# Projections in a PSUM bank of their own, scores by query halves, softmax sums inverted during attention

## The chip, the cores and the metric

One core of a Trainium2 chip runs the whole kernel in one launch. The metric is the device time in microseconds. The kernel before took 1734.54 us (median of three runs, 1734.32 to 1734.67). The engines are named as in the profile: PE (TensorE; PEld is its weight load), DVE (VectorE), ACT (ScalarE), POOL (GpSimd) and SP (SyncE, which here issues most DMAs).

## The reference

One decoder layer for four sequences of 1024 rows of 256 features, everything in f32:

```python
x = layernorm(x + self_attention(x))      # 16 heads of 16, a 32-wide rotary part shared by all heads,
                                          # low-rank keys and values (128), causal softmax, W_o
x = layernorm(x + cross_attention(x))     # one head of 256, 77 context rows, a boolean mask:
                                          # where(mask, -1e9, scores)
x = layernorm(x + moe(x))                 # 8 experts, two per row, silu gate
```

In the self-attention a score is `(q.k + q_rope.k_rope) / sqrt(48)`; the weights are the causal softmax of a row, and the output is the weighted sum of values.

## The kernel before, in words

The kernel has three stages. **Attention** runs over 16 *groups* G: sequence b = G // 4, and four heads each (`NG` groups per sequence). Matmuls take f32 operands that are split into a high and a low part, so a projection is three products. Each group is worked on twice. The *first scores* (`s1_unit`, 24 units of two matmuls, line 791) are made only to find each row's maximum, which DVE takes (`maxima`, line 1304); the maxima are turned (`turn_maxima`, item `t`, line 798), negated and placed by a DMA as row 96 of the query tile `qs` (`place_maxima`). The *second scores* (`s2_unit`, lines 863 and 864) are made transposed, keys on partitions, with the maximum already subtracted; ACT takes their exponential (line 1137), POOL zeroes the upper triangle of the diagonal blocks (line 484), and `pv_step` (line 879) multiplies them with the values and a column of ones, so that the output carries the sum of the weights as a seventeenth row.

A group has 12 steps (key tile j, query half c), `S2_STEPS`, in order of j, and 48 second-score units, which alternate between PSUM banks 4 and 5. Banks 6 and 7 hold the outputs of the two query halves; `copy_out` copies both at once when the group is done.

Between the second-score units stand *side items*, at unit numbers that `side_of` spreads by estimated costs (`COST`, `unit_cost`) between units 1 and 37: the first scores of the next group, its `t`, and in the first three sequences the projections of the next one, x (transposes), c, q, k, r (rotary), v, for each half of the rows. The first four units of the group after next come at units 43 to 46. All side items share two slots of two PSUM banks (`SLOT`, `take_slot`): an item waits until its slot's last item has been read. For a projection this means ACT's copy of the high part (`side_high`) and DVE's subtraction for the low part (`side_low`), which DVE does after the side item that follows.

SP issues the DMAs in an order written out by hand (`scores_period`): q and k parts go to DRAM scratch and come back by heads (`load_heads`, `load_klow`), the rotary rows are spread over the four heads (`place_rope`). A half of the next-but-one group's heads is loaded at second-score unit 32 (`FREED`), the other at the group's end.

**Phase two** runs in eight passes H (a half sequence each): it loads the saved outputs `ar` and their sums `den`, spread over the 16 rows of a head (`load_out`); DVE inverts the sums (`invert`, a reciprocal of 128x1024), POOL multiplies (`normalise`), ACT rounds (`att_high`), POOL subtracts (`att_low`), PE multiplies with W_o and adds x (`attn_out`). Then come layernorm (POOL makes the power -1/2, `power`), the transposes (`turn_x1`), cross scores (`xscores`, line 980), mask and softmax (`mask_factors` on POOL, four instructions; `xsoftmax` on DVE), values, layernorm, expert logits, in every second pass the choice of experts (`choose`, `counts`, `place`), and the rows' scatter by indirect DMAs on POOL (`scatter`, 8 for each of its calls).

**The expert stage** works through 72 blocks of 128 rows, and a last layernorm follows.

## Time and profile before

| | us |
|---|---|
| median of three runs | 1734.54 |
| profiled execution | 1734.5 |
| its span | 1732.4 |
| PE / DVE / ACT / POOL busy | 1391.6 / 804.1 / 651.2 / 393.9 |

The span is what lies between the first and the last instruction; 2.1 us lie around it. A busy share is an average over stages that are bound by different things, so stages are read by themselves. "PEclk" is the granted clock of TensorE as a share of full speed: 1.0 is 2.4 GHz, 0.5 is 1.2 GHz, and a number between is a mixture of the two levels in time. A busy PE at 0.5 does half the work.

### The profile page before, as it was taken

The numbers are of one execution on the slowest core, as the hardware profiler recorded it, in microseconds if no ns is written. First come the engines' busy times: TensorE is split into PE (matmuls) and PEld (weight loads), VectorE is DVE, ScalarE is ACT, GpSimd is POOL, SyncE is SP. The second block draws the span as 40 slices with busy tenths as digits, with TensorE's granted clock in tenths as the row PEclk, the third lists the DMA queues.
The fourth block names the chain that finished last, engine by engine and source line by source line (L and its number), as shares of the span: only waits on it lengthen the run. The fifth ranks groups of instructions, "written<-read, shape, count | busy, mean of one in ns | idle before, by whom it ended". The sixth has DMA issues, their size and how long they took to land.

```text
span 1732.4 us, 22349 instructions
## 1 busy us (share of the span) xinstructions
PE 1391.6 (80%) x6940; PEld 981.7 (57%) x6941; DVE 804.1 (46%) x2066; ACT 651.2 (38%) x1283; POOL 393.9 (23%) x567
## 2 busy tenths in 40 slices
PE   4788888889988888898999357665518999999990
PEld 3455555555554555555554147554416888888880
DVE  3564454445454355554652157845472333333335
ACT  2124445434444344354555213222243333333333
POOL 2101111102121011011111144454461222222224
PEclk9678899879989789998999766566558999999995
DMA  5924125621434441256320254320151111111118
GB/s 173 188 55 99 32 79 98 129 72 31 86 80 88 90 98 19 79 98 123 49 50 25 73 156 121 112 94 25 52 186 53 49 49 52 52 49 49 52 40 294
DMA packets 96316, 147.11 MB, mean 85 GB/s; under 512 B 15504, under 2 KB 50320, under 8 KB 96080
## 3 DMA queue, kind: packets, MB, share of 16 engines
q1 hardware_dynamic: 83632, 120.71, 29.6%
q0 software_dynamic: 6864, 20.01, 3.3%
q10 hardware_dynamic: 5744, 5.43, 1.0%
q8 instruction: 42, 0.69, 0.2%
q14 instruction: 34, 0.28, 0.1%
HBM read 77.62 MB, written 49.36 MB: 73 GB/s over the span
## 4 chain that ended last, share of the span: by engine, by line
PE 62%; DVE 14%; DMA 6%; POOL 5%; ACT 4%; issue 4%; SPq 3%; ACTq 0%; DVEq 0%; POOLq 0%
PE ps L1075 12%; PE ps L879 9%; PE ps L791 9%; PE ps L863 9%; PE ps L1062 7%; PE ps L864 6%; PE ps L758 4%; DMA kas<-kbs_rs 4%; DVE ps L1304 4%; DVE den L1364 3%; POOL xs L535 2%; ACT pT L1137 2%; PE ps L1083 2%; SPq L612 1%; PE ps L1045 1%
## 5 line engine op out<-in xcount | busy, mean ns | idle before, releaser
L1304 DVE CUSTOM_DVE_ANT_0 ps<-ps,tri_w 128x896 f32<-128x896 f32 (+7 forms) x512 | 379.9, 781 | 384.1 <-PE ps L791 382.5
L1137 ACT ACTIVATE pT<-ps 128x512 f32<-128x512 f32 (+3 forms) x768 | 361.8, 491 | 501.5 <-PE ps L864 497.1
L863 PE MATMUL ps<-qs,kas 97*128 97x512 f32 (+2 forms) x768 | 315.9, 414 | 26.0 <-ACT pT L1137 24.0
L791 PE MATMUL ps<-kas,qs 96*128 96x512 f32 (+2 forms) x768 | 244.7, 405 | 67.1 <-DMA kas<-kbs_rs 21.5
L484 POOL TENSOR_SCALAR_AFFINE_SELECT pT<-pT 128x256 f32<-128x256 f32 x256 | 109.7, 428 | 763.2 <-ACT pT L1137 763.1
L864 PE MATMUL ps<-qs,kbs_rs 96*128 96x512 f32 (+2 forms) x768 | 279.5, 365 | 0.0
L863 PEld LDWEIGHTS ps<-qs,kas 97*128 97x128 f32 x768 | 152.4, 198 | 195.0 <-ACT pT L1137 96.5
L791 PEld LDWEIGHTS ps<-kas,qs 96*128 96x128 f32 x768 | 147.0, 215 | 118.1 <-DVE nmax L1304 27.9
L879 PE MATMUL ps<-pT,vaug 128*17 128x512 f32 (+3 forms) x1536 | 171.9, 572 | 0.3 <-POOL pT L484 0.3
L864 PEld LDWEIGHTS ps<-qs,kbs_rs 96*128 96x128 f32 x768 | 155.1, 202 | 6.6
L1062 PE MATMUL ps<-w2s,hidT 128*128 x576 | 136.1, 379 | 0.8 <-ACT hidT L1247 0.8
L1075 PE MATMUL ps<-w13h,xbh 128*128 x288 | 120.7, 419 | 0.1
L1062 PEld LDWEIGHTS ps<-w2s,hidT 128*128 128x128 f32 x576 | 109.1, 190 | 18.6 <-issue 1.0
L1247 ACT ACTIVATE hidT<-ps 128x512 f32<-128x512 f32 x72 | 43.2, 599 | 189.5 <-PE ps L1083 189.5
L1075 PE MATMUL ps<-w13h,xbl 128*128 x288 | 114.1, 396 | 0.0
L1075 PE MATMUL ps<-w13l,xbh 128*128 x288 | 114.0, 396 | 0.0
L1557 DVE TENSOR_TENSOR hid<-ps,sil 128x512 f32<-128x512 f32 x72 | 49.8, 692 | 135.9 <-PE ps L1075 135.9
L1364 DVE RECIPROCAL den<-den 128x1024 f32<-128x1024 f32 x8 | 52.4, 6553 | 70.4 <-DMA den<-scr_o 70.4
L879 PEld LDWEIGHTS ps<-pT,vaug 128*17 128x17 f32 x1536 | 38.0, 105 | 73.5 <-issue 51.7
L459 POOL TENSOR_TENSOR mark<-nhalf 128x1 f32<-128x1 f32 x76 | 14.3, 188 | 284.0 <-DVE yb L1567 272.7
L564 POOL DMA_INDIRECT sums<-yb,ib x72 | 71.1, 987 | 33.2 <-issue 32.4
L1304 DVE DVE_READ_ACCUMULATOR2_ANT nmax<- 128x1 f32 x512 | 72.4, 141 | 0.1
(184 smaller groups left out, 1744.2 us busy)
## 6 DMA issues: line engine op xcount, KB each, us to landing
xb<-xs SPq DMA_DIRECT2D x72, 129.0 KB, 2.1
scr_q<-stg SPq DMA_DIRECT2D x16, 512.0 KB, 2.9
scr_k<-stg SPq DMA_DIRECT2D x16, 512.0 KB, 4.7
qs<-scr_q SPq DMA_DIRECT2D x64, 128.0 KB, 3.5
kas<-scr_k SPq DMA_DIRECT2D x64, 128.0 KB, 4.4
qs<-kbs_rs SPq DMA_DIRECT2D x32, 256.0 KB, 5.6
kas<-kbs_rs SPq DMA_DIRECT2D x32, 256.0 KB, 6.7
kbs_rs<-scr_k SPq DMA_DIRECT2D x64, 128.0 KB, 5.5
```

Source lines behind the costliest of these rows:

```text
L484: pool.affine_select(pT[:, U % DEEP_P, h:h + 2, 0:P], pT[:, U % DEEP_P, h:h + 2, 0:P], pattern=[[0, 2], [1, P]], compare_op=ALU.is_ge, fil ...
L564: pool.indirect_dma_start(out=sums[:, :], out_offset=bass.IndirectOffsetOnAxis(ib[:, d, :], 0), in_=yb[:, d, :], in_offset=None).then_inc( ...
L758: ins = pe.matmul(outp, a, w, start=first and n == 0, stop=n == len(terms) - 1)
L791: ins = pe.matmul(ps[:, slot + bank, 0:n_k], qs[0:KROWS, G % 2, h, i * P:(i + 1) * P], kas[0:KROWS, G % 2, h, k0:k0 + n_k], start=True, st ...
L863: pe.matmul(o, kas[:, G % 2, h, j * P:(j + 1) * P], qs[:, G % 2, h, w0:q1], start=True, stop=False)
L864: pe.matmul(o, kbs[:, h, j * P:(j + 1) * P], qs[0:KROWS, G % 2, h, w0:q1], start=False, stop=True).then_inc(s_s2, 1)
L879: ins = pe.matmul(ps[h * 32:h * 32 + HD + 1, 6 + c, q0 - c * HALF:HALF], vaug[:, b % 2, j, g * HG + h, :], pT[:, U % DEEP_P, h, 0:q1 - q0] ...
L1062: ins = pe.matmul(ps[:, 7, 0:D], hidT[:, p, c, :], wide(w2s, e, c), start=c == 0, stop=c == F // P - 1)
L1075: ins = pe.matmul(ps[:, bank + p, :], a[:, p, c, :], wide(w, e, part, c), start=k == 0, stop=k == len(terms) - 1)
L1137: act.activation(pT[:, U % DEEP_P, h, 0:q1 - q0], ps[:, 4 + n % 2, q0 - w0:q1 - w0], ACT.Exp, scale=ATT_SCALE).then_inc(s_exp, 1)
L1304: ins = dve.tensor_tensor_reduce(own_scores, own_scores, tri_w[:, T - n_k:T], 1.0, CAUSAL, ALU.add, ALU.max, col)
L1364: dve.reciprocal(den[:, H % 2, :, :], den[:, H % 2, :, :]).then_inc(s_rec, 1)
```

## The change

1. **Steps and outputs.** `S2_STEPS` runs through the first query half (four key tiles, all on the diagonal), then through the second (eight). Both halves accumulate in bank 6, one after the other; `copy_out` runs twice a group.
2. **Side items.** A projection is cut into units of one bank, and all units take bank 7 (first scores and `t` keep the two slots in banks 0 to 3). First-score units are placed at fixed unit numbers: 4 to 7 from unit 1, 8 to 23 from unit 12, `t` at 41; projection units are spread evenly from unit 2 (five or six units apart in the first three groups of a sequence). v1 moves to the fourth group. Before attention the projections go round six banks.
3. **Loads.** The first query half is loaded at unit 16, the first key half at unit 32 as before.
4. **Sums.** The sums go to DRAM (`scr_d`), come back as 128x32 (`gather_sums`, 16 KB), DVE inverts them right after the `t` of the group two later (`invert_sums`), SP saves them (`scr_r`), and `load_out` spreads the inverses. The last two groups are inverted in phase two.
5. **Phase two.** `normalise` and `att_low` move from POOL to DVE. `mask_factors` goes: DVE adds the bias row, then copies a constant over the masked places (`copy_predicated`). `scatter` is cut in two, with `power` between.

```diff
-S2_STEPS = [(j, c) for j in range(NT) for c in range(2) if c == 1 or j < NT // 2]
+S2_STEPS = [(j, 0) for j in range(NT // 2)] + [(j, 1) for j in range(NT)]
-FREED = 8 * HG
+Q_FREED = NT // 2 * HG
+K_FREED = NT * HG
-PROJ_IN = (("x0", "c0", "q0", "k0"), ("r0", "v0", "x1", "c1"), ("q1", "k1", "r1", "v1"), ())
+PROJ_IN = (("x0", "c0", "q0", "k0"), ("r0", "v0", "x1", "c1"), ("q1", "k1", "r1"), ("v1",))
+FIRST_AT, SECOND_AT, TURN_AT, AHEAD_AT = 1, 12, 41, 43
+N_RING = 6
+        for n in range(AHEAD, SECOND):
+            placed.append((FIRST_AT + (n - AHEAD) * (SECOND_AT - FIRST_AT) // (SECOND - AHEAD), ("s", G + 1, n)))
+        for n in range(SECOND, N_S1):
+            placed.append((SECOND_AT + (n - SECOND) * (TURN_AT - SECOND_AT) // (N_S1 - SECOND), ("s", G + 1, n)))
+        placed.append((TURN_AT, ("t", G + 1, 0)))
+            placed += [(2 + m * (TURN_AT - 5) // len(extra), it) for m, it in enumerate(extra)]
-SLOT = [m % 3 if m < N_FIRST else (m - N_FIRST) % 2 for m in range(len(ITEMS))]
+    if m < N_FIRST:
+        return m % N_RING
+    return (ORDINAL[m] - 1) % 2 * 2 if KIND[ITEMS[m][0]] == "max" else 7
...
+                def gather_sums(G):
+                    sp.wait_ge(s_ds[G % 2], (G // 2 + 1) * 16)
+                    if G >= 2:
+                        sp.wait_ge(s_rds[G % 2], G // 2 * 16)
+                    sp.dma_start(rd[:, G % 2, :], scr_d[G].rearrange("h (s n) -> (h s) n", n=HG * T // P)).then_inc(s_dl[G % 2], 16)
+                def save_inverses(G):
+                    sp.wait_ge(s_rd[G % 2], G // 2 + 1)
+                    sp.dma_start(scr_r[G].rearrange("h (s n) -> (h s) n", n=HG * T // P), rd[:, G % 2, :]).then_inc(s_rds[G % 2], 16)
...
                     if G >= 1:
                         save_heads_out(G - 1)
+                    if G >= 2:
+                        save_inverses(G - 2)
...
+                    sp.wait_ge(s_s2, G * N_S2 + Q_FREED)
                     if G + 2 < NGB:
-                        load_heads(G + 2, 0)
+                        load_heads(G + 2, 0, 0)
+                    saves(G, Q_FREED - 4, K_FREED - 4)
+                    sp.wait_ge(s_s2, G * N_S2 + K_FREED)
+                    if G + 2 < NGB:
+                        load_heads(G + 2, 0, 1)
                     if G + 1 < NGB:
                         load_klow(G + 1, 0)
+                    saves(G, K_FREED - 4, N_S2)
...
+                    if G >= 1:
+                        gather_sums(G - 1)
                     if G + 1 < NGB:
                         place_maxima(G + 1)
...
                 for H in range(NH2):
                     load_out(H)
+                    if H == 2:
+                        gather_sums(NGB - 1)
+                    if H == 3:
+                        save_inverses(NGB - 1)
...
-                    if u == 0 and G > 0:
-                        pe.wait_ge(s_oT, G)
+                    if j == 0 and U > 0:
+                        pe.wait_ge(s_oT, 2 * G + c)
...
+                            if u == 1 and h == 0 and G >= 1:
+                                copy_out(G - 1, 1)
+                            if u == LAST_C0 + 2 and h == 0:
+                                copy_out(G, 0)
...
+                    if G >= 2:
+                        invert_sums(G - 2)
+                def invert_sums(G):
+                    dve.wait_ge(s_dl[G % 2], (G // 2 + 1) * 16)
+                    dve.reciprocal(rd[:, G % 2, :], rd[:, G % 2, :]).then_inc(s_rd[G % 2], 1)
...
-                def invert(H):
+                def normalise(H):
                     dve.wait_ge(s_ar[H % 2], 64 * (H // 2 + 1))
                     dve.wait_ge(s_den[H % 2], 64 * (H // 2 + 1))
-                    dve.reciprocal(den[:, H % 2, :, :], den[:, H % 2, :, :]).then_inc(s_rec, 1)
+                    dve.tensor_tensor(ar[:, H % 2, :, :], ar[:, H % 2, :, :], den[:, H % 2, :, :], ALU.mult).then_inc(s_att, 1)
...
-                invert(0)
-                invert(1)
+                invert_sums(NGB - 2)
+                normalise(0)
+                att_low(0)
                 x1_stats(0)
+                normalise(1)
                 shift(0, 0)
+                att_low(1)
...
                     if H + 2 < NH2:
-                        invert(H + 2)
+                        normalise(H + 2)
                     if H >= 1:
                         logits_read(H - 1)
                     if H >= 2 and H % 2 == 0:
                         choose(H // 2 - 1)
+                    if H + 2 < NH2:
+                        att_low(H + 2)
+                    if H == 1:
+                        invert_sums(NGB - 1)
                     if H < NH2:
                         x2_stats(H)
...
                 for H in range(NH2 + 1):
+                    b, t0 = (H - 3) // 2, (H - 3) % 2 * HB
                     if H >= 1:
                         power(1, H - 1)
+                    if H >= 3:
+                        scatter(b, range(t0, t0 + 2))
                     if H + 1 < NH2:
                         power(0, H + 1)
-                    if H + 2 < NH2:
-                        normalise(H + 2)
-                        att_low(H + 2)
-                        mask_factors(H + 2)
                     if H >= 3:
-                        scatter((H - 3) // 2, (H - 3) % 2)
+                        scatter(b, range(t0 + 2, t0 + HB))
```

## Rows read from the trace of the kernel before

**Rows 1.** Windows by stage: us, busy (count) of five engines, PEclk, DMA share, GB/s.

```profile
99.90:971.70 871.80, 777.60 (x4114) 473.74 (x4115) 417.32 (x1009) 403.49 (x819) 123.83 (x262) 0.91 0.34 71
971.70:1304.00 332.30, 168.93 (x760) 149.69 (x760) 189.03 (x513) 87.65 (x129) 149.40 (x132) 0.59 0.35 107
```

**Rows 2.** Windows of attention: sequences 0 to 2 (four groups each), then groups 5, 13.

```profile
99.90:330.80 230.90, 204.06 (x1055) 126.94 (x1054) 115.16 (x277) 102.43 (x206) 32.17 (x65) 0.89 0.33 70
330.80:567.90 237.10, 208.23 (x1071) 127.74 (x1071) 115.17 (x275) 103.62 (x208) 32.55 (x66) 0.88 0.38 81
567.90:802.40 234.50, 207.53 (x1072) 127.71 (x1071) 114.98 (x275) 103.84 (x208) 32.56 (x66) 0.88 0.37 79
397.50:453.00 55.50, 49.91 (x279) 31.46 (x278) 30.40 (x73) 26.58 (x53) 9.59 (x17) 0.94 0.26 48
848.40:891.80 43.40, 41.90 (x243) 25.07 (x242) 24.51 (x66) 23.65 (x49) 6.54 (x16) 0.96 0.30 50
```

**Rows 3.** First-score matmuls grouped: busy, mean ns | idle before, what ended it.

```profile
L791 PE MATMUL ps<-kas,qs 96*128 96x512 f32 (+2 forms) x768 | 244.7, 405 | 67.1 <-DMA kas<-kbs_rs 21.5 <-DVE stg L1278 14.5 <-DVE xTl L1272 9.4
```

**Rows 4.** Windows of phase two: its start, then passes 0 to 6.

```profile
971.70:1018.64 46.94, 9.02 (x49) 7.69 (x49) 17.19 (x12) 5.98 (x8) 13.20 (x9) 0.61 0.44 128
1018.64:1042.50 23.86, 14.61 (x69) 12.95 (x69) 15.50 (x30) 4.96 (x8) 7.54 (x8) 0.64 0.59 174
1042.50:1066.34 23.84, 18.77 (x92) 16.86 (x93) 17.39 (x33) 7.95 (x13) 9.96 (x9) 0.64 0.48 135
1066.34:1097.00 30.66, 19.68 (x97) 17.76 (x97) 21.82 (x62) 9.89 (x15) 14.44 (x13) 0.61 0.41 114
1097.00:1120.86 23.86, 19.22 (x93) 17.06 (x93) 21.26 (x61) 7.96 (x13) 5.28 (x4) 0.64 0.37 123
1120.86:1158.53 37.67, 22.50 (x96) 20.18 (x97) 19.79 (x59) 9.89 (x15) 24.20 (x24) 0.59 0.29 88
1158.53:1193.00 34.47, 22.21 (x94) 19.54 (x94) 22.21 (x63) 7.84 (x13) 12.78 (x11) 0.60 0.08 28
1193.00:1228.68 35.68, 22.30 (x97) 19.98 (x97) 10.38 (x61) 8.83 (x14) 21.01 (x24) 0.60 0.17 59
```

**Rows 5.** Groups by line of the work that is removed, moved or its like.

```profile
L1364 DVE RECIPROCAL den<-den 128x1024 f32<-128x1024 f32 x8 | 52.4, 6553 | 70.4 <-DMA den<-scr_o 70.4
L535 POOL DMA_INDIRECT xs<-x2b,slots x32 | 35.1, 1098 | 9.8 <-issue 9.8
L472 POOL TENSOR_TENSOR kbs_rs<-rt,kbs_rs 32x1024 fp32r<-32x1024 f32 x8 | 18.8, 2355 | 59.0 <-ACT kbs_rs L1114 58.5 <-POOL pT L484 0.5
L520 POOL TENSOR_TENSOR attl<-ar,atth 128x1024 fp32r<-128x1024 f32 x8 | 18.8, 2348 | 11.2 <-ACT atth L1152 11.2
L1543 DVE TENSOR_TENSOR w13l<-w13l,w13h 128x1024 fp32r<-128x1024 f32 x16 | 18.3, 1218 | 0.0
```

**Rows 6.** Timeline: start us, length, instruction, [idle before]; start of phase two, then pass 1.

```profile
1001.70 6.55 DVE L1364 RECIPROCAL den<-den 128x1024 f32<-128x1024 f32 x1 [5.93 <-DMA den<-scr_o]
...
1013.57 1.93 ACT L1157 ACTIVATE x<-ps,nb,rstd 128x256 f32<-128x256 f32 x4 [14.29 <-DVE nb L1389]
...
1060.48 1.91 PE L950 MATMUL ps<-idf,x 128*128 128x128 f32 x8
1064.32 1.06 ACT L1152 ACTIVATE atth<-ar 128x1024 fp32r<-128x1024 f32 x1 [6.93 <-POOL ar L516]
1065.28 1.01 ACT L1175 ACTIVATE x1T<-ps 128x1024 f32<-128x1024 f32 x1
```

**Rows 7.** Timeline of POOL in pass 4: last of eight indirect DMAs, then the power.

```profile
1135.23 0.96 POOL L535 DMA_INDIRECT xs<-x2b,slots  x1 [0.30 <-issue]
1136.21 1.06 POOL L525 TENSOR_TENSOR rstd<-ve,nhalf 128x4 f32<-128x4 f32 x1
```

**Rows 8.** DMA issues: count, KB each, median us from issue to landing.

```profile
z<-sums ACTq DMA_DIRECT2D x8, 512.0 KB, 14.7
qs<-nmaxT SPq DMA_DIRECT2D x16, 16.0 KB, 2.2
```

More of the change, by code:

```diff
@@ L659, in scores_period @@
                     sp.wait_ge(s_s2, (G + 1) * N_S2)
-                    if G + 2 < NGB:
-                        load_heads(G + 2, 1)
+                    for which in range(2):
+                        if G + 2 < NGB:
+                            load_heads(G + 2, 1, which)
                     if G + 1 < NGB:
@@ L814, in proj @@
                         rows = xa2 if (b, h) == (0, 1) else xa
-                        for c in range(2):
-                            for t in range(HB):
-                                ins = pe.transpose(ps[:, slot + c, t * P:(t + 1) * P], rows[:, t, c * P:(c + 1) * P], idf[:, :])
+                        for t in range(HB):
+                            ins = pe.transpose(ps[:, bank, t * P:(t + 1) * P], rows[:, t, o * P:(o + 1) * P], idf[:, :])
                     elif name == "c":
@@ L821, in proj @@
                             terms += parts(*wsl(W_KV + c * DC, DC), xh[:, c, :], xl[:, c, :])
-                        ins = products(ps[:, slot, :], terms)
+                        ins = products(ps[:, bank, :], terms)
                     elif name == "q":
-                        for o in range(2):
-                            terms = []
-                            for c in range(2):
-                                terms += parts(*wsl(W_Q + c * D + o * P, P), xh[:, c, :], xl[:, c, :])
-                            ins = products(ps[:, slot + o, :], terms)
+                        terms = []
+                        for c in range(2):
+                            terms += parts(*wsl(W_Q + c * D + o * P, P), xh[:, c, :], xl[:, c, :])
+                        ins = products(ps[:, bank, :], terms)
                     elif name == "k":
-                        for o in range(2):
-                            ins = products(ps[:, slot + o, :], parts(*wsl(W_KU + o * P, P), ch[:, :], cl[:, :]))
-                    elif name == "r":
+                        ins = products(ps[:, bank, :], parts(*wsl(W_KU + o * P, P), ch[:, :], cl[:, :]))
+                    elif name == "r" and o == 0:
                         terms = []
@@ L835, in proj @@
                             terms += parts(*wsl(W_QR + c * 2 * DR, 2 * DR), xh[:, c, :], xl[:, c, :])
-                        products(ps[0:2 * DR, slot, :], terms)
-                        ins = products(ps[0:2 * DR, slot + 1, :], parts(*wsl(W_KR, 2 * DR), ch[:, :], cl[:, :]))
+                        ins = products(ps[0:2 * DR, bank, :], terms)
+                    elif name == "r":
+                        ins = products(ps[0:2 * DR, bank, :], parts(*wsl(W_KR, 2 * DR), ch[:, :], cl[:, :]))
                     else:
                         vh, vl = wsl(W_VU, D)
-                        for t in range(HB):
-                            tok = slice(t * P, (t + 1) * P)
-                            ins = products(ps[:, slot + t // 2, t % 2 * D:(t % 2 + 1) * D],
+                        for t in range(2):
+                            tok = slice((2 * o + t) * P, (2 * o + t + 1) * P)
+                            ins = products(ps[:, bank, t * D:(t + 1) * D],
                                            [(ch[:, tok], vh), (cl[:, tok], vh), (ch[:, tok], vl)])
@@ L1098, in side_high @@
                     elif name == "c":
-                        act.activation(ck_parts(b, h)[0][:, :], ps[:, slot, :], ACT.Copy).then_inc(s_ph, 1)
+                        act.activation(ck_parts(b, h)[0][:, :], ps[:, bank, :], ACT.Copy).then_inc(s_ph, 1)
                     elif name in "qk":
                         s, n = "qk".index(name), b * 2 + h
-                        if n >= 1:
+                        if n >= 1 and o == 0:
                             act.wait_ge(s_stg[s], 32 * n)
                             if name == "q":
-                                act.wait_ge(s_rs, n)
@@ L1266, in side_low @@
                 def side_low(m):
-                    name, b, h = ITEMS[m]
-                    slot = 2 * SLOT[m]
+                    name, b, h, o = ITEMS[m]
+                    bank = BANK[m]
                     dve.wait_ge(s_ph, ORDINAL[m])
```

305 lines of the change are left out of this document (139 added, 166 removed).

## Prediction

> **What bounds the kernel now.** I read the windows by stage first, then attention by sequences and groups, then phase two by passes, and only then groups of lines and the timeline, since one busy share over the span says nothing of four different stages. Attention takes 871.8 of the span's 1732.4 us and has PE busy for 777.6 of it at a granted clock of 0.91; phase two takes 332.3 us with PE busy for half of it and the clock at 0.59 [rows 1]. The expert stage and the end are not touched.
>
> In attention PE is the bound, but not at its peak. Busy time multiplied by the clock gives its work in full-speed microseconds: 204.06 x 0.89 = 181.6 in sequence 0, 208.23 x 0.88 = 183.2 and 207.53 x 0.88 = 182.6 in the next two [rows 2]. Divided by the stretch this is a yield of 0.787, 0.773 and 0.779. Group 13, with no projections and nothing late, yields 41.90 x 0.96 / 43.40 = 0.927; the best group with projections, group 5, yields 49.91 x 0.94 / 55.50 = 0.845 [rows 2]. So the loss sits where projections and loads are. PE idles for 26.8, 28.9 and 27.0 us in the three sequences, 82.7 in all (stretch less busy); ahead of the first scores alone it idles for 67.1 us, named for the heads' loads (21.5) and for DVE's subtractions, which keep a slot from the first scores (14.5 and 9.4 for the two largest) [rows 3]. The rest of the loss is half clock.
>
> In phase two a chain over four engines is the bound. Passes 0 to 3 take 23.86, 23.84, 30.66 and 23.86 us; pass 2 is longer by the choice of experts, and passes 4 to 6 take 37.67, 34.47 and 35.68 [rows 4]. Pass 1 shows the first cause: PE's transposes end at 1062.39, but ACT copies them only at 1065.28, as its `att_high` before them waits for DVE's reciprocal and POOL's product [rows 6]. Pass 4 shows the second: the power that the layernorm waits for starts at 1136.21, right behind the eighth indirect DMA on POOL [rows 7].
>
> **The change part by part.**
>
> *Projections in bank 7, first scores spread, steps by halves, loads split.* No PE work goes or comes. What can go is idle time and half clock. A projection unit now waits only for the unit before it in bank 7, five or six second-score units earlier; by group 13's pace (43.40 / 48 = 0.9 us a unit [rows 2]) that is 4.5 us, for one copy, the maximum that DVE takes in between and one subtraction. First scores no longer wait for a subtraction. The stretches with heads' loads: at the group's end nothing comes sooner, but the first score that needs that half moves from unit 9 to 12, some 2.7 us; the query half at unit 16 takes half of the bytes from unit 32. For the three sequences I take a yield of 0.87, between group 5 and group 13, nearer to group 5 because projections stay: 181.6 / 0.87 = 208.7, 183.2 / 0.87 = 210.6, 182.6 / 0.87 = 209.9, against 230.9, 237.1 and 234.5: **73 us less**. The bounds: no gain at the yield of now (0), and 112 us at group 13's 0.927; at group 5's 0.845 it is 55.
>
> New waits of attention, each taken at nothing. PE's first product of the second half waits for ACT's copy of the first, which stands on ACT behind the exponential of unit 20 while the product comes after unit 27: seven units cover it; uncovered it is half of a 1.01 us copy [rows 6] a group, 8 us. The maxima's `t` comes five units later, so their DMA, 2.2 us [rows 8], has seven units, some 6 us; uncovered it is 2.2 x 15 = 33 us. DVE's small reciprocal is 6.55 x 32 / 1024 = 0.2 us [rows 5] a group, beside PE; its wait for the gathered sums is the rival below. SP gets three small issues a group and stands idle at its waits for the second scores. Before attention the rotary low parts on POOL (2.36 us [rows 5]) go in two pieces that overlap ACT and DVE: 1.2 us for each half, **2 us**; bounds 0 and 5.
>
> *Phase two.* The eight reciprocals of 6.55 us go; products and subtractions go from 2.35 us on POOL (`att_low`; `normalise` has the same shape) to DVE, whose nearest row, a subtraction of the same shape, takes 1.22 [rows 5]. DVE thus has 6.55 - 2 x 1.22 = 4.1 us less a pass, and POOL all but the powers and the scatter. `copy_predicated` is not in the trace: between nothing and the reciprocal's 6.4 ns a column, 2.0 us for 308 columns; I take 0.5, like the addition that it replaces, hidden behind PE's output product.
>
> At the start the second reciprocal begins at 1001.70, when its sums land, and the first layernorm is applied at 1013.57 [rows 6]. Now the statistics go ahead of that wait, and behind it stand one product and the shift: 1001.7 + 1.1 for the added DMA issues (an estimate) + 1.22 + 0.2 = 1004.2. That is 9.3 us; the lower bound is 6.55 - 1.22 = 5.3.
>
> Pass 1: the copy at 1062.4 instead of 1065.28 leaves 21.0, of which PE is busy for 18.77 [rows 4, 6]; what remains is its own order, some 2.2 us of waits. Pass 0: 14.61 + 2.2, and 1 us for the layernorm before the transposes: 18. Pass 2: 2.7 less, 28. Pass 3: 2.3 less, but `att_low` now stands on DVE before the second statistics, 1.2: 22.8. In passes 4 to 6 POOL has four indirect DMAs ahead of each power instead of eight and 8 us of arithmetic; four are 5.1 us by the pitch of 1.27 (0.96 and the 0.30 before it [rows 7]), while the statistics for that power come only after PE's cross scores and output product. So they become like passes 2 and 3: 28, 22.8, 28. Sum 168.6 against 210.0: 41.4, with the start **51 us less**. The bounds: passes 0 to 3 unchanged and 4 to 6 as 2 and 3 were before (7.0 + 10.6 + 5.0), with 5.3 at the start, is 28; 3 us more from each of seven passes, if denser work lifts the clock, is 72.
>
> SP's save of the last inverses stands between the loads for passes 3 and 4 and waits for DVE in pass 1; behind it are expert weights and the load for pass 4, with a pass to spare. I take nothing; without cover, the 5.93 us that DVE waited for such a load [rows 6].
>
> Sum: 73 + 2 + 51 = 126 us from the profiled execution's 1734.5 us (span 1732.4, which is 0.04 under the median of 1734.54): **1608 us**.
>
> **Rivals.**
>
> *The clock stays.* Projections in smaller pieces still leave small pauses. If half of the 82.7 us of idle time goes and the clock stays at 0.88, attention gives 41 us: 1734.5 - 41 - 53 = 1640. For it: group 5 has few waits and still only 0.94. Against it: groups without projections hold 0.96 [rows 2]. The Trainium skill (TensorE: Matmul & The Clock Gate, section "A second HAM failure mode: psum-queue depth-cycling") has a kernel that cycles through PSUM banks and pauses briefly so often that the clock swings. Here the second scores go on cycling through two banks; by that rule it would be 1640, by group 13's row 1608 or less.
>
> *PE's order binds phase two.* Only the start and passes 4 to 6 gain, 28 us: 1734.5 - 73 - 2 - 28 = 1631. Pass 1's 18.77 us of busy PE in 23.84 speaks for it, the late copy against.
>
> *Attention does not move*, because units in the one bank wait for each other or the loads still end last: 1734.5 - 53 = 1681.
>
> *All of it comes*, at group 13's yield and a higher clock in phase two: 1734.5 - 112 - 60 - 2 = 1560.
>
> *Slower: the gathered sums come late.* DVE stops at unit 41 for a DMA that SP issues behind unit 32's loads, in the first group of a sequence behind k0's save at some unit 36. Behind DVE wait the first scores' banks; PE runs dry two units on, at unit 45. A landing as for 16 KB now, 2.2 us, comes at unit 39: no wait. One of 14.7 us [rows 8], 16 units, comes at unit 52: 7 units, 6.5 us, in 14 groups 91 us, so 1700. It decides from 126 / 14 = 9 us a group; at 10 us the time is 1748.
>
> **How the numbers follow.** Chances: forecast 0.40, clock stays 0.20, phase two bound by PE 0.10, attention unmoved 0.12, all of it 0.13, late sums 0.05. Range 1565 to 1690: it leaves out the late sums and about half of the case in which all comes, and takes in the bounds of the separate terms. Faster by over 0.2% (3.5 us, about what a measurement of this kernel can tell) holds in all but the last case: 0.94; within it 0.02; slower 0.04.
>
> **What would show it.** Right: no idle time ahead of the first scores by DVE's subtractions, windows of 205 to 212 us for a sequence's four groups at a clock over 0.92; passes of 18 to 28 us with none over 30; the power never behind a run of indirect DMAs. Wrong: idle time on DVE before the small reciprocal by the gathered sums, PE waiting for the maxima's DMA at a group's start, projection matmuls waiting for the subtraction of the unit before, or passes as long as before while the reciprocals are gone.

## The result, and the profile after

The changed kernel takes 1525.18 us, the median of four executions: 1510.85, 1521.15 and 1529.22 belong together, and one of 2510.87 was disturbed and is left out of the ratio. Before it is 1734.43 us; the ratio is 0.877 [0.870, 0.884]. The forecast of 1608 with 1565 to 1690 had the direction right and the size wrong: the gain is 209 us, not 126. The profiled execution is the fastest of the four, 1510.85 us with a span of 1509.1.

By stage, in the profiled execution: attention took 871.8 us and takes 714.8, so 157 less where 73 were forecast; the start of phase two and its passes 0 to 6 took 46.94 + 210.0 and take 38.50 + 153.3; what lies ahead of attention is 3.0 shorter. The windows of attention after (columns as in [rows 1]): the whole, sequences 0 to 2, group 5, group 13.

```profile
96.90:811.70 714.80, 683.95 (x4102) 441.56 (x4101) 430.67 (x1059) 398.99 (x864) 120.92 (x267) 0.99 0.40 88
96.90:281.00 184.10, 177.59 (x1055) 117.94 (x1055) 118.54 (x291) 102.30 (x220) 31.35 (x67) 0.99 0.39 89
281.00:465.50 184.50, 177.11 (x1072) 116.62 (x1071) 118.49 (x291) 102.97 (x222) 31.75 (x68) 1.00 0.48 105
465.50:649.70 184.20, 176.93 (x1073) 116.61 (x1072) 118.58 (x293) 102.98 (x222) 31.75 (x68) 1.00 0.46 102
328.70:376.20 47.50, 44.98 (x278) 29.79 (x277) 32.03 (x76) 26.30 (x57) 9.37 (x18) 1.00 0.31 58
691.20:732.00 40.80, 39.34 (x243) 24.82 (x242) 25.53 (x67) 22.91 (x50) 6.53 (x16) 1.00 0.29 54
```

Read the clock first: it was 0.88 to 0.89 in the three sequences of [rows 2] and is 0.99 to 1.00. Taking 0.88 as a mix of the two levels, some 160 us of the three sequences (2 x 0.11 or 0.12 of each stretch) ran at 1.2 GHz before; next to nothing does now. The three sequences lost 149.7 us: idle time of PE fell from 82.7 to 21.2 (stretch less busy, summed), 61.5 less, and busy time from 619.8 to 531.6, 88.2 less, with the same matmuls. The larger part is thus busy time. Most of that is clock, but not all need be: the run with shared slots below has longer busy time at the same clock.

What PE still waits for in the three sequences (the waits of PE: us in total, times, longest). The subtractions of the projections (`stg`, `xTl`, `ckl`) are gone from the list, and the heads' loads are down from 19.1 us to 1.2. The wait of `t` for the last maximum has grown, from 2.3 us to 7.6. Two rows of before, then all of after:

```profile
PE ps L791 <- DMA kas<-kbs_rs: 19.1, 9, 4.4
PE ps L798 <- DVE nmax L1304: 2.3, 3, 0.8
...
PE ps L868 <- ACT pT L1142: 11.8, 33, 0.7
PE ps L805 <- DVE nmax L1309: 7.6, 9, 0.9
PE ps L798 <- DMA kas<-kbs_rs: 1.2, 3, 0.5
```

The groups by line that answer to [rows 3] and [rows 5]: first scores with 5.2 us idle ahead of them instead of 67.1, the small reciprocal, product and subtraction on DVE, the masked copy, the power, the rotary low parts.

```profile
L798 PE MATMUL ps<-kas,qs 96*128 96x512 f32 (+2 forms) x768 | 218.0, 368 | 5.2 <-DVE nmax L1309 2.5
L1323 DVE RECIPROCAL rd<-rd 128x32 f32<-128x32 f32 x16 | 5.4, 337 | 35.0 <-DMA rd<-scr_d 35.0
L1375 DVE TENSOR_TENSOR ar<-ar,den 128x1024 f32<-128x1024 f32 x8 | 9.9, 1234 | 37.1 <-DMA den<-scr_r 37.1
L1379 DVE TENSOR_TENSOR attl<-ar,atth 128x1024 fp32r<-128x1024 f32 x8 | 9.8, 1224 | 7.9 <-ACT atth L1159 7.9
L1424 DVE COPY_PREDICATED sc<-mk,hidden_score 128x308 f32<-128x308 uint8 x8 | 4.0, 506 | 0.3
L508 POOL TENSOR_TENSOR rstd<-ve,nhalf 128x4 f32<-128x4 f32 x16 | 16.5, 1030 | 138.1 <-DVE ve L1399 138.1
L478 POOL TENSOR_TENSOR kbs_rs<-rt,kbs_rs 32x512 fp32r<-32x512 f32 x16 | 20.4, 1273 | 87.9 <-ACT kbs_rs L1118 86.9 <-POOL pT L490 1.0
```

Phase two after, against [rows 4]: its start, then passes 0 to 6.

```profile
811.70:850.20 38.50, 10.16 (x58) 8.21 (x56) 7.03 (x14) 6.02 (x10) 1.89 (x4) 0.62 0.41 124
850.20:866.20 16.00, 12.62 (x69) 11.26 (x69) 7.17 (x19) 4.96 (x8) 1.01 (x1) 0.82 0.48 161
866.20:887.20 21.00, 18.82 (x92) 16.95 (x92) 14.93 (x47) 7.95 (x13) 2.35 (x3) 0.69 0.33 103
887.20:912.20 25.00, 14.46 (x97) 13.28 (x97) 11.54 (x59) 9.89 (x15) 1.69 (x2) 0.75 0.58 174
912.20:935.60 23.40, 20.13 (x93) 17.94 (x93) 17.96 (x65) 7.83 (x13) 10.78 (x12) 0.65 0.60 189
935.60:958.30 22.70, 15.92 (x96) 14.85 (x97) 11.56 (x59) 9.89 (x15) 9.62 (x10) 0.80 0.69 212
958.30:980.20 21.90, 18.02 (x95) 15.87 (x94) 17.20 (x62) 7.83 (x13) 10.49 (x11) 0.73 0.30 96
980.20:1003.50 23.30, 16.55 (x97) 15.31 (x97) 11.05 (x64) 8.95 (x14) 9.93 (x10) 0.72 0.13 46
```

And the timeline of pass 1 that answers to [rows 6]: ACT's copy starts right behind the transposes instead of 2.9 us later.

```profile
884.22 1.91 PE L955 MATMUL ps<-idf,x 128*128 128x128 f32 x8
...
886.17 1.02 ACT L1182 ACTIVATE x1T<-ps 128x1024 f32<-128x1024 f32 x1 [4.76 <-PE ps L955]
```

### The profile page after: what moved, and what is told of

It reads as the page before. It is cut to its first block, busy times and chain, and to the rows that moved or that the text cites. A ratio compares the mean times of both kernels' runs of the same rounds, so it can differ in the third digit from the quotient of the medians.

```text
span 1509.1 us, 22601 instructions
## 1 busy us (share of the span) xinstructions
PE 1275.7 (85%) x6940; PEld 930.9 (62%) x6941; DVE 772.7 (51%) x2138; ACT 649.5 (43%) x1339; POOL 330.7 (22%) x528
## 4 chain that ended last, share of the span: by engine, by line
PE 71%; DVE 8%; ACT 5%; DMA 5%; issue 4%; SPq 3%; POOL 2%; ACTq 0%; POOLq 0%; DVEq 0%
PE ps L1080 14%; PE ps L868 11%; PE ps L798 9%; PE ps L884 8%; PE ps L1067 8%; PE ps L869 8%; PE ps L765 4%; PE ps L1088 2%; ACT pT L1142 2%; DVE ps L1309 2%; DMA den<-scr_r 2%; DMA kas<-kbs_rs 2%; POOL xs L518 1%; PE ps L1050 1%; PE ps L955 1%
## 5 line engine op out<-in xcount | busy, mean ns | idle before, releaser
L1142 ACT ACTIVATE pT<-ps 128x512 f32<-128x512 f32 (+3 forms) x768 | 357.8, 492 | 357.0 <-PE ps L869 353.0
L868 PE MATMUL ps<-qs,kas 97*128 97x512 f32 (+2 forms) x768 | 301.0, 395 | 18.8 <-ACT pT L1142 18.2
L869 PE MATMUL ps<-qs,kbs_rs 96*128 96x512 f32 (+2 forms) x768 | 267.8, 350 | 0.0
L868 PEld LDWEIGHTS ps<-qs,kas 97*128 97x128 f32 x768 | 144.4, 188 | 151.0 <-ACT pT L1142 80.0
L490 POOL TENSOR_SCALAR_AFFINE_SELECT pT<-pT 128x256 f32<-128x256 f32 x256 | 106.1, 416 | 577.3 <-ACT pT L1142 576.6
L798 PE MATMUL ps<-kas,qs 96*128 96x512 f32 (+2 forms) x768 | 218.0, 368 | 5.2 <-DVE nmax L1309 2.5
L798 PEld LDWEIGHTS ps<-kas,qs 96*128 96x128 f32 x768 | 139.1, 197 | 38.4 <-DVE nmax L1309 15.4
L869 PEld LDWEIGHTS ps<-qs,kbs_rs 96*128 96x128 f32 x768 | 146.5, 191 | 4.5
L884 PE MATMUL ps<-pT,vaug 128*17 128x512 f32 (+3 forms) x1536 | 144.2, 493 | 0.3 <-POOL pT L490 0.3
L1247 ACT ACTIVATE sil<-ps 128x512 f32<-128x512 f32 x72 | 43.1, 598 | 59.8 <-PE ps L1080 59.8
```

The source lines that it names most:

```text
L490: pool.affine_select(pT[:, U % DEEP_P, h:h + 2, 0:P], pT[:, U % DEEP_P, h:h + 2, 0:P], pattern=[[0, 2], [1, P]], compare_op=ALU.is_ge, fil ...
L798: ins = pe.matmul(ps[:, bank0 + bank, 0:n_k], qs[0:KROWS, G % 2, h, i * P:(i + 1) * P], kas[0:KROWS, G % 2, h, k0:k0 + n_k], start=True, s ...
L868: pe.matmul(o, kas[:, G % 2, h, j * P:(j + 1) * P], qs[:, G % 2, h, w0:q1], start=True, stop=False)
L869: pe.matmul(o, kbs[:, h, j * P:(j + 1) * P], qs[0:KROWS, G % 2, h, w0:q1], start=False, stop=True).then_inc(s_s2, 1)
L884: ins = pe.matmul(ps[h * 32:h * 32 + HD + 1, 6, q0 - c * HALF:HALF], vaug[:, b % 2, j, g * HG + h, :], pT[:, U % DEEP_P, h, 0:q1 - q0], st ...
L1142: act.activation(pT[:, U % DEEP_P, h, 0:q1 - q0], ps[:, 4 + n % 2, q0 - w0:q1 - w0], ACT.Exp, scale=ATT_SCALE).then_inc(s_exp, 1)
```

## The experiments

Each is an edit of the changed kernel, or of the kernel before where that is said. "Attention" is the stretch from the first second scores to the last; for after it is 714.8 us. Ratios stand against the kernel before, run on the same chip at the same time.

**The changed kernel again**, to learn what its times scatter by.

> The changed kernel once more, unaltered, to be the measure of the others on one chip: its first four timed runs lay between 1510.85 and 1529.22 us with the disturbed one left out. Expected 1510 to 1530 us, the windows of sequences 0 to 2 at 184 us each and passes 0 to 6 together at 153 us. If the scatter of the times comes from TensorE's clock in phase two, attention repeats to 1 us and phase two does not; if it comes from attention, the windows of the sequences differ by several us.

1521.54 us, ratio 0.876 [0.871, 0.880], four executions from 1512.73 to 1526.96. In the profiled one, of 1524.2 us, attention took 714.4, 0.4 off, so what lies between the two profiled executions is phase two. Two of its passes beside those of above:

```profile
850.50:868.50 18.00, 14.67 (x68) 13.02 (x68) 7.98 (x21) 4.96 (x8) 1.01 (x1) 0.69 0.52 170
...
940.20:966.70 26.50, 19.72 (x96) 17.79 (x97) 11.57 (x59) 9.89 (x15) 9.57 (x10) 0.63 0.60 189
```

Pass 4 takes 26.50 us at a clock of 0.63 here and 22.70 at 0.80 in the first profile, with the same instructions. The start takes 39.30 us here and the seven passes sum to 166.5.

**Projections back in the slots of the first scores.**

```
 def bank_of(m):
...
-    return (ORDINAL[m] - 1) % 2 * 2 if KIND[ITEMS[m][0]] == "max" else 7
+    return (m - N_FIRST) % 2 * 2
```

> The changed kernel, but projection units and first scores take turns in the same two slots again (bank 0 or 2) instead of projections in bank 7; all else as changed. Theory A (the shared slots cost the time, by PE's waits for DVE's subtraction and the half clock that follows them): the sequences go from 184 us back to 215 us or more, PE waits for the subtractions some 20 us in all again, group 13 (no projections) stays at 40.8. Theory B (the even spread of smaller units does it): the sequences stay under 195 us.

1557.8 us, 0.898 [0.895, 0.901]; attention 747.4, so 33 us longer. PE's waits in the three sequences, with the subtractions back:

```profile
PE ps L798 <- DVE stg L1285: 10.4, 12, 1.2
...
PE ps L798 <- DVE ckl L1282: 5.9, 6, 1.0
...
PE ps L798 <- DVE xTl L1279: 2.2, 3, 0.7
```

The waits of the prediction's argument return, 18.5 us of them, but the granted clock stays. Attention, then sequence 1 alone:

```profile
97.30:844.70 747.40, 694.90 (x4102) 440.55 (x4101) 433.46 (x1059) 398.08 (x864) 120.47 (x267) 0.99 0.39 84
...
292.40:487.50 195.10, 180.75 (x1073) 116.14 (x1072) 119.49 (x293) 102.69 (x222) 31.63 (x68) 1.00 0.45 99
```

Against after, PE is idle for 22 us more and busy for 11 more at the same clock; what makes busy time longer at the same clock is not shown. The sequences take 195.1 to 196.0 us, just outside what theory B allowed and far from theory A's 215. So with everything else changed, sharing the slots costs 33 us, of which these waits are 18.5, and no half clock. In the kernel before, half clock did stand behind such a wait (0.50 from 121.8 to 128.5 us, behind one of 1.29 us for `ckl`), so what the bank is worth depends on the other parts; from this side it is 33 of the 157 us.

**First scores and `t` at their old units.**

```
+OLD_AT = (1, 2, 4, 7, 9, 10, 12, 13, 15, 16, 18, 19, 21, 22, 24, 26, 28, 30, 32, 33)
...
-        for n in range(AHEAD, SECOND):
-            placed.append((FIRST_AT + (n - AHEAD) * (SECOND_AT - FIRST_AT) // (SECOND - AHEAD), ("s", G + 1, n)))
-        for n in range(SECOND, N_S1):
-            placed.append((SECOND_AT + (n - SECOND) * (TURN_AT - SECOND_AT) // (N_S1 - SECOND), ("s", G + 1, n)))
-        placed.append((TURN_AT, ("t", G + 1, 0)))
+        for n, k in enumerate(OLD_AT):
+            placed.append((k, ("s", G + 1, AHEAD + n)))
+        placed.append((35, ("t", G + 1, 0)))
```

> The changed kernel, but first scores and the turned maxima at the unit numbers that the kernel before gave a group without projections (4 to 23 at units 1 to 33, the second half from unit 9, the turn at 35); bank 7 and the places of the projection units as changed. Theory A (shared slots): sequences stay within 4 us of 184, plus the heads' loads, whose waits at unit 9 come back with 1 to 4 us in six groups, 16 us in all. Theory B (the even spread): group 13 goes from 40.8 back to 43.4 us with a granted clock of 0.96, and the sequences to over 195 us.

1589.92 us, 0.917 [0.914, 0.920]; attention 783.8, 69 us longer, and the clock falls to 0.95:

```profile
96.70:880.50 783.80, 724.43 (x4103) 452.17 (x4101) 424.26 (x1060) 403.88 (x864) 119.67 (x267) 0.95 0.37 80
```

Against after, PE is busy for 40 us more and idle for 29 more. Sequence 0 takes 197.2 us, over the 195 of theory B, but group 13 takes 41.80 us at full clock and not 43.4. Of the two parts of attention that were undone singly, the places (69 us) and the bank (33), the places are the larger. They hold two things apart: the first score of the second head half comes at unit 9 instead of 12 (the loads), and none are left for the group's last units. The next two take one each.

**Only the second half at unit 9.**

```
-FIRST_AT, SECOND_AT, TURN_AT, AHEAD_AT = 1, 12, 41, 43
+FIRST_AT, SECOND_AT, TURN_AT, AHEAD_AT = 1, 9, 41, 43
```

> The changed kernel with one number changed: the first scores of the second half begin at unit 9 instead of 12 (the turn stays at 41). The kernel with all the old places lost 69 us of attention (714 to 784); this tells how much of it is the wait for the heads' second half, whose landing PE then met at unit 9 with 20.7 us of idle time in six groups and half clock behind it. Theory L (loads): groups 3, 4, 7, 8, 11 and 12 grow by 3 to 7 us each, 20 to 40 us in all, and the other groups not. Theory E (the empty end of a group, units 35 to 43): under 20 us, about the idle time itself.

1554.84 us, 0.895 [0.893, 0.898]; attention 745.6, 31 us longer, as theory L had it. Ahead of the first scores PE waits for 20.4 us on loads (after: under 2), 2.5 to 4.4 us a time, in the last and the first group of a sequence alone. In group 4 the windows are up to the wait's end, behind it, and the rest of the group; then the first score that ended the wait:

```profile
285.00:295.10 10.10, 7.75 (x52) 5.46 (x50) 6.32 (x21) 6.52 (x14) 2.44 (x6) 1.00 0.96 174
295.10:301.90 6.80, 5.83 (x25) 2.67 (x26) 2.33 (x5) 0.77 (x2) 0.41 (x1) 0.50 1.03 251
301.90:337.40 35.50, 34.39 (x198) 23.10 (x199) 20.54 (x48) 18.58 (x41) 3.66 (x9) 1.00 0.30 83
```

```profile
296.07 1.01 PE L798 MATMUL ps<-kas,qs 96*128 96x512 f32 x2 [3.08 <-DMA kas<-kbs_rs]
```

A wait of 3.08 us is followed by half clock and then by full clock again. Three units later in the order, 2.7 us by the prediction's working, is what removes both here.

**Only the end: first scores done by unit 33, `t` at 35.**

```
-            placed.append((SECOND_AT + (n - SECOND) * (TURN_AT - SECOND_AT) // (N_S1 - SECOND), ("s", G + 1, n)))
+            placed.append((SECOND_AT + (n - SECOND) * (35 - SECOND_AT) // (N_S1 - SECOND), ("s", G + 1, n)))
-        placed.append((TURN_AT, ("t", G + 1, 0)))
+        placed.append((35, ("t", G + 1, 0)))
```

> The changed kernel, but the first scores of the second half are spread from unit 12 to 33 and the turn stands at 35, so that no first score stands in units 36 to 42. Theory E (an empty end of the group costs): stretches of half clock at unit 43 or 35 come back in many groups, group 13 goes from 40.8 to over 42, attention from 714 to 735 us or more. Theory L: attention stays under 722 us.

1563.61 us, 0.898 [0.894, 0.903]; attention 755.9, 41 us longer, beyond the 735 of theory E. In group 2, `t` waits for the last maximum and then second scores stand alone on PE, pacing themselves by ACT's exponentials (waits of 0.2 to 0.7 us). The timeline, with 16 like matmuls of `pv_step` before and behind the fall of the clock, then the windows up to it and behind it:

```profile
233.67 0.27 PE L805 MATMUL ps<-idf,nmax 128*32 128x128 f32 x1 [2.38 <-DVE nmax L1309]
233.87 1.91 PE L884 MATMUL ps<-pT,vaug 128*17 128x512 f32 x16
...
236.98 0.44 PE L868 MATMUL ps<-qs,kas 97*128 97x384 f32 x1 [0.29 <-ACT pT L1142]
...
241.77 3.19 PE L884 MATMUL ps<-pT,vaug 128*17 128x512 f32 x16
```

```profile
194.60:239.20 44.60, 40.77 (x232) 26.43 (x230) 29.59 (x66) 24.09 (x50) 6.20 (x13) 1.00 0.49 120
239.20:246.00 6.80, 6.60 (x29) 3.47 (x30) 0.61 (x4) 1.74 (x6) 2.49 (x4) 0.50 0.00 0
```

Groups 2, 6 and 10 take 52.7 to 52.8 us instead of 46.4; the others grow by 1 to 4 us, and most show no half clock: group 13 takes 42.20 us at 1.00. Whether the 2.38 us wait or the second scores alone lower the clock in group 2 is not isolated. 31 and 41 make 72, beside 69 for both at once: the two halves of the edit add.

**The order by query halves alone, on the kernel before.**

```
-S2_STEPS = [(j, c) for j in range(NT) for c in range(2) if c == 1 or j < NT // 2]
+S2_STEPS = [(j, 0) for j in range(NT // 2)] + [(j, 1) for j in range(NT)]
```

> The kernel before, with one part of the change alone: the second scores go through the first query half and then through the second; outputs stay in two banks and all else as before. Theories A and B both say that the order by itself gives nothing: sequences 225 to 240 us, 1725 to 1745 us in all. A third theory (C: small second scores side by side at the group's start and wide ones in the middle suit ACT's exponentials better than their alternation): the sequences fall by 10 us or more each, and the whole to under 1705 us.

1718.7 us, 0.990 [0.986, 0.994], so some 17 us less than before by the median. Nine executions scatter from 1705.79 to 1729.49; the profiled one is the fastest of them, and its attention takes 843.1 us, 29 less than before. The clock goes from 0.91 to 0.93:

```profile
98.30:941.40 843.10, 752.00 (x4102) 462.11 (x4101) 416.88 (x1008) 402.80 (x818) 117.78 (x261) 0.93 0.35 74
```

PE still idles for 63.8 us ahead of the first scores (before: 67.1), and busy time is 25.6 us less, so this part's gain is mostly clock, not waits. The time lies between what theories A and B and theory C had. The prediction gave the order no term of its own.

**The new places alone, on the kernel before**: whole projections, evenly spread, in the shared slots, and undivided loads.

```
-    for it, cost in zip(main, costs):
-        placed.append((BEGIN + int((END - BEGIN) * so_far / sum(costs)), it))
-        so_far += cost
...
+        for n in range(AHEAD, SECOND):
+            placed.append((1 + (n - AHEAD) * 11 // (SECOND - AHEAD), ("s", G + 1, n)))
+        for n in range(SECOND, N_S1):
+            placed.append((12 + (n - SECOND) * 29 // (N_S1 - SECOND), ("s", G + 1, n)))
+        placed.append((41, ("t", G + 1, 0)))
...
+            extra = [(name[0], b + 1, int(name[1])) for name in PROJ_IN[g]]
+            placed += [(2 + m * 36 // max(len(extra), 1), it) for m, it in enumerate(extra)]
```

> The kernel before with one part of the change alone: first scores at the changed kernel's unit numbers (second half from unit 12, turn at 41) and projections, whole and in the shared slots, spread evenly. If places are what keeps the clock up, attention falls from 872 us by as much as the changed kernel lost when they were taken away, 50 to 70 us, to 1665 to 1685 us in all. If places help only once projections have a bank of their own and come in halves, the waits for the subtractions and their half clock stay, and attention falls by the loads' waits alone, 15 to 35 us: 1700 to 1720.

1676.47 us, 0.967 [0.963, 0.970], inside the first range of the expectation; attention 811.8, 60 less than before.

```profile
99.90:911.70 811.80, 729.78 (x4102) 463.58 (x4101) 427.59 (x1009) 398.93 (x818) 118.27 (x261) 0.94 0.37 77
```

Busy time is 48 us less than in [rows 1], idle time 12: the places work mostly through the clock. Groups without projections take 44 us, those with them 53 to 62, and waits for `stg` (18.5 us ahead of the first scores), `ckl` (7.4) and loads (6.9) remain. Order and places alone make 77 to 89 of the 157 (with the order's 17 us by the median, or the 29 of its fastest execution); the other 68 to 80 come only with the bank, the smaller projections and the divided loads on top. The last two weren't tried apart, and none of the three alone on the kernel before.

**The large reciprocals back on DVE** (the sums are loaded in place of their inverses; the small reciprocals stay).

```
-                        sp.dma_start(den[half, p, g // 2, :], inverses[:, :, cols].to_broadcast([HG, HD, HALF])
+                        sp.dma_start(den[half, p, g // 2, :], rows[:, HD:HD + 1, cols].to_broadcast([HG, HD, HALF])
...
                     dve.wait_ge(s_den[H % 2], 64 * (H // 2 + 1))
+                    step(dve.reciprocal(den[:, H % 2, :, :], den[:, H % 2, :, :]))
```

> The changed kernel, but phase two loads the sums, not their inverses, and DVE inverts 128x1024 of them (6.55 us) ahead of each product, as before; the small inversions during attention stay. Theory P (the reciprocals were on phase two's chain): the start and each pass that the reciprocal ends last grow, 6.5 us at the start, some 6 in pass 0, 3 in the passes without a choice of experts and 6 in those with one, 25 to 40 us in all: 1545 to 1562 us. Theory Q (POOL's queue was what held phase two, and PE's order hides a reciprocal): under 12 us more, 1515 to 1533.

1549.79 us, 0.893 [0.890, 0.897], 28 us over the unaltered repeat. The start and passes 0 to 2:

```profile
812.60:862.80 50.20, 9.67 (x59) 7.78 (x57) 20.05 (x16) 6.02 (x10) 1.88 (x4) 0.59 0.35 107
862.80:885.10 22.30, 14.24 (x69) 12.59 (x69) 13.41 (x19) 4.95 (x8) 1.01 (x1) 0.65 0.40 131
885.10:906.50 21.40, 15.59 (x93) 14.36 (x93) 17.49 (x35) 7.95 (x13) 2.01 (x2) 0.74 0.06 15
906.50:941.70 35.20, 19.68 (x96) 17.76 (x97) 22.21 (x75) 9.89 (x15) 2.01 (x2) 0.60 0.58 176
```

The start grows by 10.9, pass 0 by 4.3 and pass 2 by 8.7 over the repeat; passes 1 and 3 to 6 by less than 1 each or not at all. That is 24 of the 28. So the reciprocals are on the path at the start and in passes 0 and 2, and hidden in the other passes.

**Product and subtraction back on GpSimd; the scatter in one run of eight; both.**

```
+                def normalise(H):
...
+                    pool.tensor_tensor(ar[:, H % 2, :, :], ar[:, H % 2, :, :], den[:, H % 2, :, :], ALU.mult).then_inc(s_att, 1)
...
+                    if H + 2 < NH2:
+                        normalise(H + 2)
+                        att_low(H + 2)
...
-                def normalise(H):
...
-                    dve.tensor_tensor(ar[:, H % 2, :, :], ar[:, H % 2, :, :], den[:, H % 2, :, :], ALU.mult).then_inc(s_att, 1)
...
```

```
-                    if H >= 3:
-                        scatter(b, range(t0, t0 + 2))
                     if H + 1 < NH2:
                         power(0, H + 1)
                     if H >= 3:
-                        scatter(b, range(t0 + 2, t0 + HB))
+                        scatter(b, range(t0, t0 + HB))
```

> The changed kernel, but the products with the inverses and the subtractions of the low parts are back on POOL (2.35 us each instead of 1.22), between the power of the first layernorm and the second piece of the scatter. Theory P: they cost their difference where they are on the chain, 2 to 3 us a pass at most, 5 to 15 us in all: 1526 to 1536 us. Theory Q (POOL's queue): powers wait for them and for the scatter again; passes 3 to 6 grow by 5 us or more each and the whole by over 25 us.

> The changed kernel, but the eight indirect DMAs of a pass stand together behind both powers, as before. Theory P: with the products gone from POOL the 10 us of scatter end before the next power is wanted, so no more than 4 us in all: 1511 to 1530 us. Theory Q: the next pass's first power waits for the run of eight as it did before, 3 to 8 us in each of passes 3 to 6, 12 to 30 us in all.

> The changed kernel with both things given back to POOL: products and subtractions after the first layernorm's power, and the scatter in one run of eight behind them. Singly they cost 8 and 2 us. If POOL's queue is long only with both (4.7 us of arithmetic and 10 of indirect DMAs ahead of the next power), the passes 4 to 6 grow to 28 us or more each and the whole to 1540 to 1560 us; if they only add, 1530 to 1536.

Arithmetic on GpSimd: 1529.62 us, 0.881 [0.877, 0.884]. One run of eight: 1523.61, 0.877 [0.873, 0.881]. Both: 1533.62, 0.884 [0.882, 0.886]. Against the repeat's 1521.54 that is 8, 2 and 12 us; the intervals of the 8 and the 2 overlap the repeat's, and only the 12 is clear of it. The long passes of before, 34 to 38 us, don't return. The longest of these passes is 29.7, pass 4 with both edits:

```profile
941.10:970.80 29.70, 19.91 (x96) 17.59 (x97) 13.07 (x57) 9.88 (x15) 20.32 (x19) 0.65 0.57 188
```

With both edits the power still waits for the statistics, 89.7 us in 13 times. Whether the long passes need the reciprocals on DVE and the work on GpSimd together wasn't tried.

**Two repairs**: DVE takes the first shift ahead of the second product, and SP saves the last inverses behind the load for pass 4.

```
+                shift(0, 0)
                 normalise(1)
-                shift(0, 0)
...
-                    if H == 3:
+                    if H == 4:
                         save_inverses(NGB - 1)
```

> The changed kernel with two orders mended: on DVE the first layernorm's shift goes ahead of the product that waits for the second half's loads, and on SP the last inverses are saved after the load for pass 4, not before it. In the trace of the changed kernel the shift stands behind a product that waits for a landing at 843.8 us, and in pass 2 DVE waits 7.0 us (3.0 in the repeat) for that load. Expected: the start 3 us shorter (35 to 36 us from the last group to pass 0 instead of 38.5), pass 2 without the wait and 0 to 3 us shorter, 1512 to 1520 us in all. If both waits only hide others, 1517 to 1525.

1515.88 us, 0.874 [0.871, 0.876]. The start takes 37.1 us, against 35 to 36 expected, and DVE's waits for the inverses fall from 37.1 us in three times to 30.1 in two: the one in pass 2 is gone. The median is some 6 us below the repeat, but the intervals overlap, so it isn't shown to be faster than after.

## Why the prediction was wrong

*The step that failed is "for the three sequences I take a yield of 0.87, between group 5 and group 13", and its upper bound, "112 us at group 13's 0.927".* After, the three sequences yield 177.59 x 0.99 / 184.10 = 0.955, then 0.960 and 0.961. The term was 73 us and measured 150 in the sequences. The mechanism, less idle time and less half clock, was right; the ceiling wasn't one. Group 13 ran at 0.96, so its yield had half clock in it. It was not the case of "nothing late" that the prediction took it for: at its end, behind `t`, second scores stand alone on PE and pause for the exponentials, no wait is longer than 0.77 us, and then the clock is 0.50. The group up to there, the stretch behind it, and the last three pauses:

```profile
848.40:886.40 38.00, 36.49 (x213) 22.69 (x211) 22.71 (x55) 22.38 (x45) 5.72 (x14) 1.00 0.34 56
886.40:888.40 2.00, 2.00 (x11) 0.42 (x13) 0.61 (x4) 0.43 (x2) 0.41 (x1) 0.50 0.04 8
```

```profile
883.34 0.44 PE L863 MATMUL ps<-qs,kas 97*128 97x384 f32 x1 [0.29 <-ACT pT L1137]
...
884.54 0.39 PE L863 MATMUL ps<-qs,kas 97*128 97x256 f32 x1 [0.20 <-ACT pT L1137]
...
885.58 0.38 PE L863 MATMUL ps<-qs,kas 97*128 97x256 f32 x1 [0.15 <-ACT pT L1137]
```

The changed places fill that end with first scores, and group 13 then runs at 1.00. The same row [rows 2] held the better measure: PE was busy for 41.90 / 43.40 = 0.965 of it, and after, the sequences are busy for 0.965, 0.960 and 0.961 of theirs. Full clock at that busy share would have given 181.6 / 0.965 = 188 us a sequence, some 135 less in the three. That is seen afterwards: a busy share counts time at half clock too, and it held because group 13's is 39.34 / 40.80 = 0.964 after as well.

*The work was overstated too.* Busy time times clock was 181.6, 183.2 and 182.6; after, at nearly full clock, the same matmuls make 175.8, 177.1 and 176.9, 3% less. The difference is 17.6 us in the three sequences, which with the 135 is about the whole 150. Its cause stays open. Half clock doing less than half the work isn't it: with `t` at 35 a step's 16 matmuls take 1.91 us at full clock and 3.19 at half, 1.67 times and not twice, so a busy PE at 0.5 did more than half the work. By that ratio the 160 us at half clock cost some 64 us (an estimate), less than the 88 that busy time fell. With the shared slots busy time grew by 11 us at the same clock, so waits can lengthen it too.

*Group 13's like were forecast at no gain*: groups 12 to 15 took 169.3 us and take 162.0, 7 less, group 13 alone 43.40 and now 40.80.

*The rival "the clock stays" fell.* It had the trace's own argument, group 5 with few waits at 0.94; after, group 5 runs at 1.00. The Trainium skill (TensorE: Matmul & The Clock Gate, section "A second HAM failure mode: psum-queue depth-cycling") has the clock swing where a kernel cycles through PSUM banks with brief pauses. The second scores go on cycling through two banks here and pause for the exponentials (11.8 us in 33 waits), and the clock is 0.99 to 1.00, so that rule isn't borne out by the trace after. The end of group 13 before is nearer to it: brief pauses alone, and half clock behind them. In the experiments half clock stood behind load waits of 2.5 to 4.4 us, and behind groups' ends with second scores alone.

*The costs taken at nothing in attention* were nothing: no wait for ACT's copy, for the maxima's DMA or for a subtraction stands among PE's waits. One wait that the prediction didn't name grew: `t` waits for the last maximum, 5.3 us more in the three sequences. The time ahead of attention fell by 3.0, forecast 2.

*The slower rival did not happen.* DVE waited for the gathered sums for 35.0 us in four times, 32.1 of them once at attention's end, where nothing is queued that matters; a load lands in 4.2 us (median), twice the 2.2 of the favourable case and far from the 14.7 of the other. With `t` at 35 DVE waited for 82.7 us in 14 times, and PE's waits for maxima of first scores still came to 1.1.

*Phase two came out near its sum, but not by the causes named.* The start lost 8.4 us in the profiled execution and 7.6 in the repeat (forecast 9.3). The 1.1 us for added DMA issues had no row; after, the two issues took 0.53 and 0.57, and the loads that the second product waits for landed 32.1 us behind attention's end instead of 30.0. The second product stands ahead of the shift and waits for them, which one of the two repairs mends. The seven passes take 166.5 in the repeat (168.6), pass by pass 18.0, 21.1, 26.5, 24.1, 26.5, 23.9 and 26.4 against 18, 21, 28, 22.8, 28, 22.8 and 28. The profiled execution's 153.3 lies 13 under that with a higher clock, most of all in passes 0, 4, 5 and 6. Of the causes, the reciprocals are worth 28 of the 51 by undoing and GpSimd's queue 12; the remaining 11 are not isolated (the mask's factors, and both together). Passes 4 to 6 were forecast to lose 29.0 us by a shorter queue on GpSimd; they lost 31.0 in the repeat, but undoing that cause gives 12 us in all, so the agreement there is luck as far as is shown. In pass 1 the first cause has two parts, and undoing either alone brings nothing back: 21.4 us with the reciprocals, 21.0 with the products on GpSimd. The power behind eight indirect DMAs [rows 7] was read right, but undoing the scatter's division alone costs nothing that can be told: a row that shows what an instruction stood behind does not show that it would have started sooner.

*One cover failed.* SP's save of the last inverses "with a pass to spare" made DVE wait 6.97 us in pass 2 in the profiled execution and 3.04 in the repeat, for the load of pass 4. The price had been set at 5.93 without cover. Without the wait pass 2 took 24.5 us, with it 25.0 and 26.5, which the scatter of these passes doesn't let one tell apart.

What stays open, beside the cause of the longer busy time: how the 68 to 80 us of attention that need all parts together divide among the bank, the halved projections and the divided loads. The bank alone is 33 when undone.

## What to carry to other kernels

Before taking a stretch as a ceiling, look at its granted clock: where it is below full, separate the busy share from the clock, and price the good case as work at full clock divided by the best busy share. Where a matmul engine is the bound, a wait of a few microseconds can cost more than its length (20.4 us of waits, 31 us of attention), and so can the end of a group where its engine has only work that waits for another. So price an edit that removes the last of these in a stage with the clock back as a whole as one of the cases. Whether the parts alone would have added up to less than all of them isn't shown: only two of them were tried alone. A consumer that is moved a few units later can remove a wait for a transfer that is no faster.

## What the runs showed of the hardware

- The 20.4 us of load waits with the second half at unit 9 lengthened attention by 31 us, half clock behind them included. The shared slots' waits for subtractions, none over 1.2 us and 18.5 us in all in the three sequences, left the clock at 0.99 and lengthened attention by 33 us.
- At the end of group 13 before, the clock fell to 0.50 behind pauses of 0.77 us and less; after, 33 pauses of at most 0.7 us for the exponentials in the three sequences stand beside a clock of 0.99 to 1.00. What makes the difference isn't isolated.
- With `t` at 35, 16 matmuls of `pv_step` took 1.91 us at full clock and 3.19 at half.
- The same passes of the same program ran at a clock of 0.63 or of 0.80, and took 26.50 or 22.70 us; attention repeated to 0.4 us.
- A reciprocal of 128x32 takes 0.337 us, not the 0.2 that follows from the 6.55 of 128x1024 in proportion; the masked copy of 128x308 takes 0.506 us, what was taken for it.
